# The four engines' instruction orders in the middle stage of a two-layer decoder, laid anew

## What was changed

Only the order of the calls in the four lists changes. The set of calls, the instructions in them, their waits, buffers and banks are the same. What moves, of a pass of the loop (a cut; the lines between are left out):

```
 tensor
+  hidden_turn(g+1)                     first in the pass (was behind y_back)
   ...
+  z(0)
   rates
-  z(0)
   y_back(g-1)
-  hidden_turn(g+1)
+  ln3 turn(g+1)                        (was between heads 6 and 7)
   t(0), head 0
+  z(1), choice_reduce(g+1)             (were between heads 2 and 3, 8 and 9)
   head 1, head 2, head 3, t(1)
+  z(2)                                 (was behind head 15)
   head 4
+  choice_logits(g+1)                   (was between heads 11 and 12)
   ...
+  t(3)
   zq_turn(0)
-  t(3)
-  expert_input(g+1, 0, 0)
   key_query(2), zq(2), zq_step(2)
+  weights_turn(g+1)
   zq_turn(1)
-  weights_turn(g+1), expert_input(g+1, 0, 1)
   key_query(3)
-  rows(g+1, 0), biases(g+1)
   zq(3), zq_step(3), zq_turn(2)
+  rows(g+1, 0), expert_input(g+1, 0, 0), biases(g+1), expert_input(g+1, 0, 1)
   zq_turn(3), then experts' inputs, rows and outputs in another interleaving
 scalar
   fast_input
+  ln3 root(g+1)                        (was behind head 2)
   y
   z_square(0)
+  choice_input(g+1)                    (was behind head 6)
   rates_exp                            (was ahead of z_square(0))
   ...
+  choice_exp(g+1)                      between head copies 8 and 9 (was behind 15)
   ...
   zq_turned(3)                         ahead of the last gelu (was behind the second)
 vector
   experts_added
+  hidden_added(g+1)                    (was behind z_var(0))
   ln4 moments, ln4 unit
+  ln3 moments, ln3 unit(g+1)           (were behind z_unit(0) and z_var(1))
   rates_in
-  rates_vector
   z_var(0), y_added(g-1), z_unit(0)    (y_added was ahead of z_var(0))
+  rates_vector
   rate(0), grad(0), z_var(1), grad_mean(0), z_unit(1), grad_dot(0), ...
+  z_var(2), grad_less(0), choice_best(g+1), grad_dot(1), z_unit(2), grad_mean(1), step(0), ...
+  choice_weights, grad_less_mean(1), choice_parts, grad_less(1), rate(2), step(1), ...
+  z_unit(3), grad_less_mean(2); rate(3) behind grad_dot(3); zq_var(2), grad_less_mean(3)
 gpsimd
-  keep(g), hidden(g+2)                 at the start of the pass
+  gain(2), grad_along(1)               (were the other way round)
+  keep(g), grad_unit(3), hidden(g+2), grad_along(3)
```

Two lines of the diff itself, of DVE's list:

```
-                    y_added_vector(dve, S, g - 1)
-                    z_var_vector(dve, S, g, 0)
```

More of the change, by code:

```diff
@@ L2650, in _ @@
                 for g in range(-1, GROUPS + 1):
+                    hidden_turn_tensor(pe, S, g + 1)
                     y_first_tensor(pe, S, g - 1)
@@ L2706, in _ @@
                     zq_turn_tensor(pe, S, g, 2)
+                    weight_rows_tensor(pe, S, g + 1, 0)
+                    expert_input_tensor(pe, S, g + 1, 0, 0)
+                    biases_tensor(pe, S, g + 1)
+                    expert_input_tensor(pe, S, g + 1, 0, 1)
                     zq_turn_tensor(pe, S, g, 3)
@@ L2752, in _ @@
                     fast_input_scalar(act, S, g)
+                    rstd_of(act, S, "ln3", g + 1)
                     y_scalar(act, S, g - 1)
+                    z_square_scalar(act, S, g, 0)
+                    choice_input_scalar(act, S, g + 1)
                     rates_exp_scalar(act, S, g)
-                    z_square_scalar(act, S, g, 0)
                     z_rstd_scalar(act, S, g, 0)
+                    z_square_scalar(act, S, g, 1)
                     head_scalar(act, S, g, 0)
+                    z_rstd_scalar(act, S, g, 1)
                     head_scalar(act, S, g, 1)
                     head_scalar(act, S, g, 2)
-                    rstd_of(act, S, "ln3", g + 1)
-                    z_square_scalar(act, S, g, 1)
+                    choice_reduced_scalar(act, S, g + 1)
                     head_scalar(act, S, g, 3)
-                    z_rstd_scalar(act, S, g, 1)
+                    z_square_scalar(act, S, g, 2)
                     head_scalar(act, S, g, 4)
+                    z_rstd_scalar(act, S, g, 2)
                     head_scalar(act, S, g, 5)
                     head_scalar(act, S, g, 6)
-                    choice_input_scalar(act, S, g + 1)
                     head_scalar(act, S, g, 7)
                     head_scalar(act, S, g, 8)
-                    choice_reduced_scalar(act, S, g + 1)
+                    choice_exp_scalar(act, S, g + 1)
                     head_scalar(act, S, g, 9)
@@ L2816, in _ @@
                     expert_gelu_scalar(act, S, g + 1, 7, 0)
+                    zq_turned_scalar(act, S, g, 3)
                     expert_gelu_scalar(act, S, g + 1, 7, 1)
@@ L2822, in _ @@
                     experts_added_vector(dve, S, g)
+                    hidden_added_vector(dve, S, g + 1)
                     moments_of(dve, S, "ln4", g, x_cur, "moe0_added")
                     unit_of(dve, S, "ln4", g, x_cur, "ln3", g)
+                    moments_of(dve, S, "ln3", g + 1, x_next, "dense_added")
+                    unit_of(dve, S, "ln3", g + 1, x_next, "ln4", g)
                     rates_in_vector(dve, S, g)
+                    z_var_vector(dve, S, g, 0)
+                    y_added_vector(dve, S, g - 1)
@@ L2826, in _ @@
+                    z_unit_vector(dve, S, g, 0)
                     rates_vector(dve, S, g)
-                    y_added_vector(dve, S, g - 1)
-                    z_var_vector(dve, S, g, 0)
-                    hidden_added_vector(dve, S, g + 1)
-                    z_unit_vector(dve, S, g, 0)
-                    moments_of(dve, S, "ln3", g + 1, x_next, "dense_added")
                     rate_vector(dve, S, g, 0)
                     grad_vector(dve, S, g, 0)
+                    z_var_vector(dve, S, g, 1)
@@ L2834, in _ @@
                     grad_mean_vector(dve, S, g, 0)
-                    z_var_vector(dve, S, g, 1)
-                    unit_of(dve, S, "ln3", g + 1, x_next, "ln4", g)
                     z_unit_vector(dve, S, g, 1)
-                    rate_vector(dve, S, g, 1)
                     grad_dot_vector(dve, S, g, 0)
                     grad_means_vector(dve, S, g, 0)
+                    rate_vector(dve, S, g, 1)
                     grad_less_mean_vector(dve, S, g, 0)
                     grad_vector(dve, S, g, 1)
+                    z_var_vector(dve, S, g, 2)
@@ L2843, in _ @@
+                    grad_less_vector(dve, S, g, 0)
+                    choice_best_vector(dve, S, g + 1)
+                    grad_dot_vector(dve, S, g, 1)
+                    z_unit_vector(dve, S, g, 2)
                     grad_mean_vector(dve, S, g, 1)
-                    grad_less_vector(dve, S, g, 0)
                     step_vector(dve, S, g, 0)
-                    grad_dot_vector(dve, S, g, 1)
                     grad_means_vector(dve, S, g, 1)
-                    choice_best_vector(dve, S, g + 1)
+                    choice_weights_vector(dve, S, g + 1)
@@ L2914, in _ @@
                     gain_gpsimd(pool, S, g, 3)
+                    keep_gpsimd(pool, S, g)
                     grad_unit_gpsimd(pool, S, g, 3)
+                    hidden_gpsimd(pool, S, g + 2)
                     grad_along_gpsimd(pool, S, g, 3)
```

70 lines of the change are left out of this document (28 added, 42 removed).

## The computation

```
x = x + L0_attn(norm(x))          # attention with a learnt importance
x = x + L0_xattn(norm(x), ctx)    # attention to ctx, an LSTM, a dense block
x = x + L0_ffn(norm(x))           # 8 experts, the best one alone counts
x = x + L1_attn(norm(x))          # 16 heads, one inner gradient step (below)
x = x + L1_xattn(norm(x), ctx)
x = x + L1_ffn(norm(x))           # 8 experts, the best two count
```

```
lr   = sigmoid(xk @ theta + tb)              # one rate per token and head
Z    = xk @ W + b
grad = gradient of || gain * unit(Z) + beta - (xv - xk) ||^2 by Z    # unit: a norm over 64
dW   = (lr * xk)^T grad, likewise db         # one step, causal within the sequence
Zq   = xq @ (W - dW) + (b - db)
out  = (xq + gain * unit(Zq) + beta) @ wo
```

## Baseline

| what | value |
|---|---|
| median of three runs | 2487.97 us |
| the profiled execution's own time, and its span | 2483.59 us, 2481.7 us |
| PE, DVE, ACT, POOL busy | 81%, 66%, 46%, 28% of the span |
| first start of L2079 in the middle stage, last | 1043.6 us, 1837.4 us |
| one group, from 1384.14 to 1497.06 us | 112.92 us, PE busy 104.43 |

### Profiler output for the unedited kernel

The page is one execution under the profiler, slowest core; times in us unless marked ns, Lnnn a source line. Parts: engine busy times, 40 slices in busy tenths (PEclk is TensorE's granted clock), DMA queues, the critical chain, the costliest instruction groups (busy, mean ns, idle before and its releaser), DMA issues. The chain is left out here.

```text
span 2481.7 us, 38911 instructions
## 1 busy us (share of the span) xinstructions
PE 2004.5 (81%) x15025; PEld 1218.9 (49%) x15025; DVE 1635.7 (66%) x3304; ACT 1151.4 (46%) x1980; POOL 689.3 (28%) x425
## 2 busy tenths in 40 slices
PE   2677787778778996799898989999898458888887
PEld 1445565556556785344444444444444234444433
DVE  3687888788753456394857667584947367677753
ACT  1576677667743442344444444444444134444432
POOL 0474467447720001041422223241404000000000
PEclk9977887787778998799999999999998579999999
DMA  2000000000005000000000000000000000000000
GB/s 73 1 8 8 6 4 8 8 6 4 8 1 145 13 1 1 1 1 1 2 0 1 1 1 1 1 1 1 1 1 1 9 5 9 9 9 9 10 5 9
DMA packets 40534, 23.57 MB, mean 9 GB/s; under 512 B 17648, under 2 KB 36896, under 8 KB 40352
## 3 DMA queue, kind: packets, MB, share of 16 engines
q1 hardware_dynamic: 40352, 21.10, 3.2%
HBM read 18.99 MB, written 2.10 MB: 8 GB/s over the span
## 5 line engine op out<-in xcount | busy, mean ns | idle before, releaser
L2382 DVE TENSOR_TENSOR arena<-arena,lower_banks 128x512 f32<-128x512 f32 x128 | 84.3, 685 | 145.2 <-PE lower_banks L2351 99.9
L2977 DVE TENSOR_TENSOR arena<-arena,lower_banks 128x512 f32<-128x512 f32 x128 | 86.6, 682 | 94.5 <-ACT arena L2968 94.5
L426 ACT ACTIVATE arena<-upper_banks 128x512 f32<-128x512 f32 x192 | 107.3, 593 | 83.5 <-PE upper_banks L397 54.7
L2968 ACT ACTIVATE arena<-lower_banks,moe_b 128x512 f32<-128x512 f32 x128 | 87.8, 687 | 121.2 <-PE lower_banks L2958 119.4
L2374 ACT ACTIVATE arena<-lower_banks,moe_b 128x512 f32<-128x512 f32 x128 | 87.1, 687 | 122.8 <-PE lower_banks L2390 94.1
L2364 PE MATMUL lower_banks<-hid_w,moe_w 128*128 128x512 f32 x256 | 140.0, 642 | 1.0 <-DVE fw_b L2463 1.0
L539 POOL TENSOR_TENSOR score_mha<-score_mha,row_max_mha 128x1024 f32<-128x1024 f32 x64 | 121.4, 1902 | 53.0 <-DVE row_max_mha L477 53.0
L397 PE MATMUL upper_banks<-ident,score_mha 128*128 128x128 f32 x512 | 106.6, 355 | 33.6 <-ACT arena L426 17.8
L2958 PE MATMUL lower_banks<-c_xT,moe_w 128*128 128x512 f32 x256 | 127.8, 614 | 0.0
L2984 PE MATMUL upper_banks<-arena,moe_w 128*128 128x512 f32 x256 | 123.9, 598 | 3.7 <-DVE arena L2977 3.7
L2390 PE MATMUL lower_banks<-arena,moe_w 128*128 128x512 f32 x256 | 126.0, 594 | 0.0
(11 more groups left out here) (464 smaller groups left out, 5279.6 us busy)
## 6 DMA issues: line engine op xcount, KB each, us to landing
ctx_cur<-in_ctx_dram SPq DMA_DIRECT2D x16, 256.0 KB, 2.9
moe_w<-in_L_ffn_W_dram SPq DMA_DIRECT2D x2, 1024.0 KB
out_dram<-arena SPq DMA_DIRECT2D x8, 256.0 KB, 2.3
arena<-in_mask_Bx1x1xS_ff_dram SPq DMA_DIRECT2D x16, 64.0 KB, 2.7
arena<-in_L_xattn_lstm_w_dram SPq DMA_DIRECT2D x1, 512.0 KB, 4.9
hid_w<-in_L_xattn_ffn_w_dram SPq DMA_DIRECT2D x2, 256.0 KB, 3.0
hid_w<-in_L_xattn_w_dram SPq DMA_DIRECT2D x2, 256.0 KB
fw_q<-in_L_attn_wq_dram SPq DMA_DIRECT2D x1, 512.0 KB
```

The lines of the kernel that those rows point to most:

```text
L426: nc.scalar.activation(PT[:, 4 * half:4 * half + 4, :], pair[2][:, 512 * half:512 * half + 512].rearrange("k (p q) -> k p q", p=4), ACT.Copy)\
L2382: nc.vector.tensor_tensor(expert_hid[:, e % 2, c, :], expert_hid[:, e % 2, c, :], bank(ROW_BANK), ALU.mult)\
L2968: nc.scalar.activation(plan.hid[:, e % plan.ring, c, :], bank(i % 2), ACT.Relu, bias=w["moe1_b1"][:, e, c:c + 1])\
L2977: nc.vector.tensor_tensor(hid, hid, bank(ROW_BANK), ALU.mult).then_inc(S["moe1_scaled"], 1)
```

## Forecast, written ahead of the run

The bound was taken to change within a group: PE, then DVE with POOL, a last-tile chain, PE again. Terms summed to -3.6 us a group, seven times plus 2.1 is -23.1; forecast about 2465 us, range 2443 to 2486.

## Measured

The kernel now needs 1.2% less time.

The changed kernel takes 2456.98 us (median of four runs, 2456.02 to 2457.73) against 2487.31 for the kernel before in the same call: a ratio of 0.9878, 95% interval [0.9861, 0.9895], 30.3 us less. The forecast was 2465 with a range of 2443 to 2486. The profiled execution took 2457.07, its span is 2455.1 where it was 2481.7.

A forecast was written before the change was run, and what follows sets the result against it.

The forecast's parts named there:

- full gain: Rival: no new half-clock stretch and DVE-POOL holds at -1.2; -4.85 us a group, 2456 us, chance 0.24.
- (a): DVE's stretch: hidden_added and ln3 work leave it, rates_vector and y_added enter; -1.1 us a group.
- (b): Group start: first tile's Z goes ahead of the rates on PE and starts sooner; -0.35 us a group.
- (c): DVE: six pairs of dependent operations get something between them; -0.7 us a group.
- (d): DVE beside POOL: three held operations come free, four others are caught, grad_dot of tile 3 waits less; -0.8 us a group.
- The operations named as free: DVE: first_of_max's second operation, the scores' parts and the rate of tile 3, no longer held by POOL.
- The feared ties: Places where DVE and POOL come ready within a tenth; if they go to POOL, the bound is +3.3 us.
- (e): PE's turn of tile 3: wait falls from 3.19 to some 0.6 us, no half clock behind it; -1.5 a group.
- (f): Passes of tiles 2 and 3: new PE waits bring a half-clock stretch at an even chance; +0.85 us a group.
- (g): Once per run: first pass +2.1 us as two experts' inputs queue behind the rows; last pass 0 ± 2.
- The slower rival: PE's clock stays down from key_query of tile 2 to its turn; +4.65 us a group, 2523 us, chance 0.10.
- the collisions' rival: Late choice_best behind ACT's copies and lost DVE-POOL ties eat the gain; -0.65 us a group, 2485 us, chance 0.16.

The follow-up runs named there:

- Experiment 1: Kernel before with only the start of a group in the new order on PE, ACT and DVE: 2480.77 us, ratio 0.9974.
- experiment 5: Kernel before with the new start of a group and, besides, tile 1's Z early on PE, ACT and DVE: 2468.69 us, ratio 0.9936.
- experiment 6: Kernel of experiment 4 with the gain of tile 2 late again on DVE and POOL, as in the kernel before: 2455.82 us, ratio 0.9876.
- experiment 7: Kernel of experiment 4 with rate and z_unit of tile 3 back behind tile 2's subtraction of the mean on DVE: 2458.51 us, ratio 0.9892.
- experiment 3: Changed kernel with PE's four fillers back at their old places around key_query of tiles 2 and 3: 2455.57 us, ratio 0.9870.
- Experiment 9: Changed kernel with both first experts' inputs on PE just ahead of zq of tile 3: 2459.81 us, ratio 0.9882.
- experiment 4: Changed kernel with one filler, the first experts' input, moved on PE to just ahead of zq of tile 3: 2447.82 us, ratio 0.9838.
- Experiment 10: Kernel of experiment 4 with choice_exp back behind all sixteen head copies on ACT: 2449.67 us, ratio 0.9839.
- experiment 8: Kernel of experiment 4 with a group start meant to be shorter for DVE, reordered on PE, ACT and DVE: 2461.40 us, ratio 0.9903.

## Afterwards

### Why the prediction was right, and where it was so by luck

The time lies inside the range, 8 us under the forecast and at the number of the rival "full gain"; that rival's reason, no new stretch at half clock, is not what happened. Of the signs, DVE's stretch ended 72.5 us after the group's start, sooner than the 73 to 74 that were set.

**(a) and (b), -1.45 a group.** (b) is right: z_var of tile 0 starts 0.5 sooner, grad of tile 0 0.4. (a) counted the ln3 unit as work on the bound. Experiment 1 shows that it covered two waits, and experiment 5 that its move pays together with tile 1's earlier Z, a move to which the prediction gave no term. With that, grad of tile 1 comes 1.1 sooner behind grad of tile 0 (8.3 for 9.4), so the number came out nearly right for a reason that lacked its other half. rates_vector was hidden as forecast: its third operation is held 1.5 (1392.66), and grad waits for that gain in any case.

**(c) and (d), -1.5.** These are the sum's mis-sized terms: together they measured -2.4. From grad of tile 1 to grad of tile 2 it is 20.1 in place of 21.2 (undone by experiment 6: +1.04), from there to grad of tile 3 13.4 in place of 14.8 (experiment 7: +1.33). The operations named as free are free and the four named as caught are caught (at 1412.82, 1415.72, 1430.04 and 1443.53), for 1.25, 1.50, 0.77 and 0.8, a little less than the 4.85 laid out. The last of them cost DVE's stretch nothing: grad to step of tile 3 is 11.5 as before, since the sum of tile 2 (zq_var), now ahead of that subtraction, removes a wait of 0.62 for ACT's root, which makes up most of it and had no term. Against this, grad_dot of tile 3 still waits 1.13 for POOL, where 0.7 was laid. The feared ties went to DVE. One stands in the rows: POOL's grad_along of tile 0, and of tile 2 for comparison.

```profile
1401.74 2.94 POOL L2533 TENSOR_TENSOR arena<-arena,fw_small 128x1024 f32<-128x1024 f32 x1
...
1429.05 1.90 POOL L2533 TENSOR_TENSOR arena<-arena,fw_small 128x1024 f32<-128x1024 f32 x1 [2.43 <-DVE fw_small L2513]
```

DVE's subtraction (1401.69, two SBUF inputs) began 0.05 ahead of POOL's operation and took its plain 1.22; POOL's took 2.94 where the same operation takes 1.90, so POOL waited. This is as the Trainium skill ("SBUF — State Buffer", "Who interferes with whom") has it: the ports that DVE and POOL share are locked by one of them at a time, and the order of issue decides who blocks. The bound of +3.3 for lost ties could have been narrowed beforehand, since the trace of the kernel before holds such a tie, at the subtraction of tile 3, with the same outcome:

```profile
1454.01 1.23 DVE L2527 TENSOR_TENSOR fw_o<-fw_o,hid_w 128x1024 f32<-128x1024 f32 x1
```

```profile
1454.06 2.94 POOL L2533 TENSOR_TENSOR fw_gbe<-fw_b,hid_w 128x1024 f32<-128x1024 f32 x1 [1.62 <-DVE hid_w L2513]
```

**(e), -1.5.** Right: a wait of 0.41, forecast 0.6, and full clock behind it; experiment 3 brings the long wait and the half clock back.

**(f), +0.85.** This term was half of what it cost. A stretch at half clock came at tile 3 in six of the seven groups, and in three of them another at zq of tile 2. The group without any takes 107.47, the seven together 109.2: 1.7 a group. The stretch at tile 3 alone costs 1.6 (109.03), the other on top of it 0.4 (109.4), since the wait at tile 3 shrinks from 2.1 to 0.97 and takes most of it up. The two stretches in the group that starts at 1267.21, and the wait ahead of the second:

```profile
1327.24:1330.64 3.40, 3.40 (x5) 1.31 (x6) 3.24 (x3) 0.45 (x1) 2.34 (x1) 0.50 0.00 0
1337.50:1340.90 3.40, 2.99 (x4) 1.32 (x5) 2.71 (x3) 0.63 (x1) 0.00 (x0) 0.50 0.00 0
```

```profile
1337.91 2.07 PE L2418 MATMUL upper_banks<-fw_zq,c_xT 128*128 128x512 f32 x2 [0.97 <-DVE fw_zq_sb L2621]
```

The reasoning took the density of the waits to decide, and that holds in part. The first of these stretches came behind waits of 1.15 and 0.64; like waits brought none in the other four groups. Experiment 9 shows a single wait of 2.1 doing it, experiment 4 the waits of 1.15 and 0.64, with 1.28 and 1.26 to follow, doing it in one group of the seven, the fourth. (e) and (f) cancel, which experiment 3 shows directly.

**(g), +2.1 and 0 ± 2.** The first pass costs 1.4, as experiment 3 confirms, where it costs nothing; from the start of the last group to the end it is 2.6 less, all of it in that group.

So the sum's -3.6 against a measured -4.2 has two errors in it, 0.9 too little gain in (c) and (d) and 0.9 too little cost in (f), that nearly cancel, and this is luck; most of the 0.6 that is left comes from working the sum on a group of 112.9 where their mean is 113.4. Of the 8 us, that is 4.2, the last group 2.6 and the first pass 0.7, less the 3.9 by which the stage begins later in this execution; and the 4.4 that I added for the median did not come, which fits that later start, but was not tried. The slower rival did not come: each stretch at half clock in the seven groups ended after some 3.4 us, as in the earlier trace rows, but for two of 6.8 in the first group. The prediction's "each time" was too strong all the same: the kernel before has one of 10.2 in its first group and one of 6.8 in its sixth. Nor did the collisions' rival: choice_best came in time for choice_exp to wait 0.77 where it had waited 2.48, and the copies held behind it caught up.

```profile
1409.55 0.23 ACT L2290 ACTIVATE choice<-choice 128x32 f32<-128x32 f32 x1 [0.77 <-DVE choice L2284]
1409.69 1.67 ACT L2411 ACTIVATE arena<-upper_banks 128x512 f32<-128x512 f32 x3
1411.62 0.60 ACT L2411 ACTIVATE arena<-upper_banks 128x512 f32<-128x512 f32 x1 [0.26 <-PE upper_banks L2405]
```

The three copies run back to back, and from the fourth on they wait for PE again. Experiment 10 puts the exponential back with no effect.

The parts that were tried account for the gain. By the starts of L2079 the seven groups of experiment 4 are 38.7 us shorter than before; 17.2 came with the start and tile 1's Z (experiment 5), 7.1 with the gain of tile 2 (6), 10.3 with the rate of tile 3 (7). They were tried in two different kernels, so the sum of 34.6 is a rough one; the early choice and the early Z of tile 2 were not tried by themselves.

Open is when a wait brings a stretch at half clock: the same wait of 2.1 at zq of tile 3 brought none in one group of the changed kernel (the window at 1229.89), 2.6 none in two groups before, 3.2 none in three of experiment 5. And whether an order exists in which PE's first 40 us and DVE's stretch both shorten was not found: experiment 8 was the one try.

### What to carry to other kernels

Before an operation is counted as a gain because it leaves the busy engine, look whether it stands in a wait of that engine for another: then its move pays in full only together with the step that ends the wait. Spread the fillers of the matrix engine so that no single wait stays long, rather than collect them at one place: moving one matmul pair into the longest wait was worth 9 us here, a third of what the whole new order gave. And where two engines hold each other's operations, list who is held beside whom, old and new; such a list forecast here which operations would be held, and to within 0.2 us for how long.
